# Local attention on one core: VectorE's key split moves ahead of the norm's statistics and of the recurrence's cell

## Chip, core and metric

One core of one Trainium2 chip. The metric is the device time of one execution in microseconds (us). The kernel before has a median of 1267.5 us in three runs (1266.44 to 1267.74).

## What is computed

A decoder of two layers over x of 32 sequences, 128 tokens, 128 features (f32). Each sublayer adds its result to x after a layer norm. In order: a latent attention with 16 heads, a local attention whose keys and values come from a second input, a gated recurrence over the 32 sequences, an attention with relative positions, a product with matrices chosen by an index, and a mixture of experts. The change lies in the local attention, which shares its stage with the recurrence:

```python
qp  = (q @ Wq).reshape(b, L, nh, dh) / math.sqrt(dh)      # q = layernorm(x); nh = 16, dh = 8
kvp = kv @ Wkv                                            # kv = the second input
ck_e = _extend(k.reshape(b, C, w, 1, dh))                 # chunks of w = 64: previous, own, next
attn = jnp.einsum('bcxhd,bzyode->bcxhey', cq, ck_e)       # the chunk axis of ck_e is summed
probs = jax.nn.softmax(attn, axis=-1)
out = ctx.reshape(b, L, dm) @ Wc
...
ft = sigmoid(xt @ wf.T + c @ uf.T + bf); it = sigmoid(...); gt = tanh(...)
c  = ft * c + it * gt                                     # the recurrence's cell
```

## The kernel before

The stage treats one unit, which is one sequence of 128 tokens, per body; `body_quads` (line 73) runs bodies 0 to 3, then a loop of four bodies per pass for b = 4 to 27, then bodies 28 to 31. Every engine has its own program of bodies in a fixed order, written by hand, and they meet only at semaphores (`then_inc` and `wait`). An engine takes its instructions in order: one that waits holds what stands behind it.

Body b works on several units at once: it finishes unit b - 1 (normalise, output, residual), weighs unit b, scores unit b + 1, prepares unit b + 2 (projection, split of queries and keys, first score) and norms unit b + 3. The recurrence runs beside it, three units behind: cell(b - 3), step_stats(b - 1).

Scores are taken in bf16 parts. The keys (k3T: both chunks and their sum, 192 columns) are split into three parts, laid out by partition:

- `key_top_1` (GpSimd, line 945, instruction L950) rounds the keys to bf16 into key_top;
- `key_rest_of` (VectorE, line 1239, L1241) takes the parts away that key_top holds already and writes key_rest;
- `key_top_2` (GpSimd, L955) rounds key_rest into key_top again;
- `key_stack` (VectorE, L1248) takes what is left and writes kstack, the stationary operand of the scores.

The four are chained by the semaphore B.ks, which each raises by one. GpSimd's body in this stage is, in this order, step_norm(b - 2) of the recurrence, query_parts(b + 2), key_top_1(b + 2), ln_rstd(b + 3) (L643, power -0.5 of the variance), key_top_2(b + 2).

The norm of unit b + 3 on VectorE is `ln_stats` (L498 statistics, L502 a memset, L503 aggregate, L506 vareps) and, later in the body, `ln_apply` (L648 xn), which needs GpSimd's rstd. The cell is three instructions (L1280, L1282, L1285). step_stats is L1272 and L1276. A row maximum (`largest`, L1256) reduces the scores of four heads that TensorE has just written (`score`, L2243); there is one space for them, so each score product waits for the maximum before it. place_max (L1264, L1266) puts the four maxima of a unit into the query stack.

TensorE's body is: score_turned 0 and 1 of unit b (L2263), score 1 of unit b + 1, state (L2294), score_sums, turn_out (L708), project, score 2, weigh 0 and 1, turn_attn (L623), turn_v, output (L633), score 3, turn_step, score_turned 2 and 3, turn_queries, score_sums, weigh 2, turn_again, weigh 3, score 0 of unit b + 2, inputs (L2288), turn_normed (L548). Score 0 of a unit waits for its kstack:

```python
if r == 0:
    wait(pe, B.qT, n + 1)
    wait(pe, B.ks, 4 * (n + 1))
wait(pe, B.mx, n * R + r)
```

ScalarE's body takes the exponentials, copies out of PSUM and squashes the gates. SP fetches one matrix per unit for a later stage, after TensorE's projection of that unit.

Of the kernel before, what the change touches and what calls it, by code (L numbers as in the profile page):

```python
# [43 lines left out]
def wait(eng, sem, count):  # L44

    if isinstance(count, int) and count <= 0:
        return
    eng.wait_ge(sem, count)  # L48
# [46 lines left out]
def decoder(nc, t, out):  # L95
    with ExitStack() as ctx:
# [397 lines left out]
        def ln_stats(dve, q, b, prev):  # L494

            prev = prev + q.base
            wait(dve, q.aggr, prev)
            dve.bn_stats(stats[:, :], X[:, at(b), :]).then_inc(q.stats, 1)  # L498
            wait(dve, q.stats, prev + 1)
            wait(dve, q.xn, prev)  # L500
            wait(dve, q.var, prev)
            dve.memset(carrier[0:1, :], 0.0)  # L502
            dve.bn_aggr(meanvar[:, :], stats[:, :]).then_inc(q.aggr, 1)  # L503
            wait(dve, q.aggr, prev + 1)
            wait(dve, q.rstd, prev)
            dve.tensor_scalar(vareps[:, :], meanvar[:, 1:2], LN_EPS, None, ALU.add).then_inc(q.var, 1)  # L506
# [128 lines left out]
        def residual_y(dve, q, n):  # L635
            wait(dve, q.y, n + 1)
            dve.tensor_tensor(X[:, at(n), :], X[:, at(n), :], q.y_space.unsqueeze(1), ALU.add)\
               .then_inc(q.x, 1)
# [6 lines left out]
        def ln_apply(dve, q, b, n):  # L645
            wait(dve, q.rstd, q.base + n + 1)
            wait(dve, q.xnT_ps, q.base + n)
            dve.tensor_scalar(xn[:, :, :], X[:, at(b), :], meanvar[:, 0:1], rstd[:, 0:1],  # L648
                              ALU.subtract, ALU.mult).then_inc(q.xn, 1)
# [61 lines left out]
        def normalise(dve, q, n):  # L711

            turned = q.out_bank[:, 0:R // 2 * S].rearrange("s (h k) -> s h k", h=H)
            wait(dve, q.oT_ps, q.first + n + 1)
            wait(dve, q.on, n)
            dve.reciprocal(recip[:, :].unsqueeze(2), turned[:, :, HD:HD + 1]).then_inc(q.rec, 1)
            wait(dve, q.rec, q.first + n + 1)
            wait(dve, q.attn_free, n)
            dve.tensor_tensor(attn[:, 0, :, :], turned[:, :, 0:HD], recip[:, :].unsqueeze(2).broadcast_to([S, H, HD]),
                              ALU.mult).then_inc(q.on, 1)  # L720
# [354 lines left out]
        def _(dve):  # L1075
# [156 lines left out]
            def cross_attention():  # L1232
                def key_sums(n, par):
                    wait(dve, B.kv, 2 * n + 1)
                    first, second = [k3T[:, par, c * 64:(c + 1) * 64].unsqueeze(1).broadcast_to([128, 2, 64]) for c in range(2)]
                    dve.scalar_tensor_tensor(out=k3T[:, par, BOTH:2 * BOTH].rearrange("s (c k) -> s c k", c=2), in0=first,
                                             scalar=one_rows[:, 0:1], in1=second, op0=ALU.subtract, op1=ALU.add).then_inc(B.kv, 1)

                def key_rest_of(n, par):
                    wait(dve, B.ks, 4 * n + 1)  # L1240
                    dve.scalar_tensor_tensor(out=key_rest[:, :], in0=key_top[:, :], scalar=consts[:, C_PARTS:C_PARTS + 1],  # L1241
                                             in1=k3T[:, par, 0:KEYS], op0=ALU.mult, op1=ALU.add).then_inc(B.ks, 1)

                def key_stack(n, four):
                    wait(dve, B.ks, 4 * n + 3)
                    wait(dve, B.s2, (n - 3) * R)
                    wait(dve, B.s2b, (n - 3) * 2)
                    dve.scalar_tensor_tensor(out=kstack[:, four, :], in0=key_top[:, :], scalar=consts[:, C_PARTS + 1:C_PARTS + 2],  # L1248
                                             in1=key_rest[:, :], op0=ALU.mult, op1=ALU.add).then_inc(B.ks, 1)

                def largest(n, par, r):

                    wait(dve, B.s, n * R + r + 1)
                    if r == 0:
                        wait(dve, B.nm, 2 * (n - 1))
                    dve.tensor_reduce(rowmax[:, par, PT * r:PT * r + PT].rearrange("s (h b) -> s b h", b=2), B.max_space,  # L1256
                                      AX.X, ALU.max, negate=True).then_inc(B.mx, 1)

                def place_max(n, par):

                    top, low = stacks[:, par, :, MAX_SLOT:MAX_SLOT + 1], stacks[:, par, :, MAX_SLOT + 1:MAX_SLOT + 2]
                    wait(dve, B.mx, (n + 1) * R)
                    wait(dve, B.qT_ps, n + 1)
                    dve.tensor_copy(top, rowmax[:, par, :].unsqueeze(2)).then_inc(B.nm, 1)  # L1264
                    wait(dve, B.nm, 2 * n + 1)
                    dve.tensor_tensor(low, rowmax[:, par, :].unsqueeze(2), top, ALU.subtract).then_inc(B.nm, 1)  # L1266

                def step_stats(n, par):
                    wait(dve, C.aggr, C.base + n)
                    wait(dve, B.x, n + 1)  # L1270
                    dve.sem_inc(k0.carry, 1)
                    dve.bn_stats(stats4[:, 0, :], X[:, at(n), :]).then_inc(C.stats, 1)  # L1272
                    wait(dve, C.stats, C.base + n + 1)
                    wait(dve, C.xn, C.base + n - 1)
                    dve.sem_inc(k0.carry, 1)
                    dve.bn_aggr(meanvar4[:, par, 0, :], stats4[:, 0, :]).then_inc(C.aggr, 1)  # L1276

                def cell(s):
                    wait(dve, C.f, s + 1)
                    dve.scalar_tensor_tensor(out=keep[:, :], in0=gates[:, 0, :], scalar=1.0, in1=cell2[:, :],  # L1280
                                             op0=ALU.add, op1=ALU.mult).then_inc(C.keep, 1)
                    dve.scalar_tensor_tensor(out=fresh[:, :], in0=gates[:, 1, :], scalar=1.0, in1=gates[:, 2, :],  # L1282
                                             op0=ALU.add, op1=ALU.mult).then_inc(C.fresh, 1)
                    wait(dve, C.fresh, s + 1)
                    dve.scalar_tensor_tensor(out=cell2[:, :], in0=keep[:, :], scalar=0.5, in1=fresh[:, :],  # L1285
                                             op0=ALU.mult, op1=ALU.add).then_inc(C.cell, 1)
# [70 lines left out]
                def body(b, four, left):  # L1357
                    par = four % 2
                    inside = not isinstance(b, int)
                    if left >= 1:  # L1360
                        largest(b + 1, 1 - par, 1)
                    if not inside and b < 4:
                        [prepare_positions, prepare_shift_rows, prepare_steps, prepare_biases][b]()
                    if inside or b > 0:
                        normalise(dve, B, b - 1)
                    if left >= 2:
                        key_sums(b + 2, par)
                    if left >= 1:
                        largest(b + 1, 1 - par, 2)
                    if inside or b > 0:  # L1370
                        residual_y(dve, B, b - 1)
                    if left >= 1:
                        largest(b + 1, 1 - par, 3)
                        place_max(b + 1, 1 - par)
                    if left >= 3:
                        ln_stats(dve, B, b + 3, b + 3)
                    if left >= 2:
                        key_rest_of(b + 2, par)
                    if inside or b > 2:
                        cell(b - 3)  # L1380
                    if left >= 2:
                        key_stack(b + 2, (four + 2) % 4)
                    if left >= 3:
                        ln_apply(dve, B, b + 3, b + 3)
                    if inside or b > 0:
                        step_stats(b - 1, 1 - par)
                    if left >= 2:
                        largest(b + 2, par, 0)
# [21 lines left out]
                place_max(0, 0)  # L1410
                largest(1, 1, 0)
                body_quads(dve, body)
                normalise(dve, B, NB - 1)
                cell(NB - 3)
# [1332 lines left out]
```

## Time and profile before

| what | value |
|---|---|
| median of 3 runs | 1267.5 us |
| the profiled execution, its own time | 1270.13 us |
| its span, first to last instruction | 1268.4 us |
| mean granted TensorE clock | 0.947 |
| PE busy | 1060.7 us (84%) |
| DVE busy | 920.6 us (73%) |
| ACT busy | 820.3 us (65%) |
| POOL busy | 594.3 us (47%) |

PE is TensorE (PEld its weight loads), DVE VectorE, ACT ScalarE, POOL GpSimd. L12 is line 12 of the kernel before. The profile shows one execution; times in a timeline are us from the start of its span. A row of the timeline gives the start, the duration, the engine, the line and what it writes and reads; in brackets the time that its engine stood idle before it and what released it. Instructions of one engine overlap by some hundredths of a us, since the next one starts while the one before still writes. The local attention's bodies run from about 306 to 650 us of the span.

### The profile page before, as it was taken

Reading aid. Unit: us, or ns where it says so; the run is one execution under the profiler, and the core shown is the slowest. Engines: PE = TensorE matmul, PEld = TensorE weight load, DVE = VectorE, ACT = ScalarE, POOL = GpSimd, SP = SyncE. Lnnn points to the kernel's source line nnn. Section 1 sums busy time; section 2 is a strip of 40 time slices with the busy share of each in tenths; the row PEclk is TensorE's granted clock in tenths of the full one; section 3 lists DMA queues with packets and bytes.
Section 4 is the critical chain, followed back from the end, with each engine's and each line's share of the span. In section 5 each row is a group of like instructions: output and inputs, shape, how many; then the busy total and the mean of one; then the engine's idle time right before and its main releaser. Section 6 shows DMA issues by size and latency. Waiting matters only on the chain. (4 is left out here: it accounts for less than half of the span.)

```text
span 1268.4 us, 39928 instructions
## 1 busy us (share of the span) xinstructions
PE 1060.7 (84%) x11897; PEld 697.3 (55%) x11897; DVE 920.6 (73%) x3418; ACT 820.3 (65%) x1705; POOL 594.3 (47%) x954
## 2 busy tenths in 40 slices
PE   3788888865788988898967688988897659999998
PEld 1455555542455555555543466666665536666665
DVE  3799999954777777777722488898888557777764
ACT  2699999953667777777742688888886323333331
POOL 6899999912333333333312476777777600000000
PEclk9899999995889999999988899999998779999999
DMA  7200000002100000000001588888886340000000
GB/s 198 64 11 9 10 9 8 2 12 59 33 9 8 6 6 6 6 6 6 7 14 52 175 244 234 249 245 246 246 251 192 104 133 9 10 9 8 8 10 17
DMA packets 109870, 93.04 MB, mean 73 GB/s; under 512 B 9378, under 2 KB 107939, under 8 KB 109523
## 3 DMA queue, kind: packets, MB, share of 16 engines
q1 hardware_dynamic: 108722, 91.43, 24.7%
q8 instruction: 46, 0.75, 0.2%
q10 hardware_dynamic: 1056, 0.48, 0.1%
q14 instruction: 46, 0.37, 0.1%
HBM read 53.87 MB, written 38.01 MB: 72 GB/s over the span
## 5 line engine op out<-in xcount | busy, mean ns | idle before, releaser
L905 POOL TENSOR_TENSOR rr<-ms_eps,minus_half 128x32 f32<-128x32 f32 x31 | 168.7, 5443 | 13.4 <-DVE ms_eps L1120 12.8
L601 PE MATMUL psum<-identb,stacks 128*128 128x128 bf16 x1800 | 139.8, 226 | 28.7 <-DVE stacks L594 12.1
L601 PEld LDWEIGHTS psum<-identb,stacks 128*128 128x128 bf16 x1800 | 111.9, 101 | 60.0 <-issue 19.5
L1449 DVE CUSTOM_DVE_ANT_0 summed<-psum,pos_score 128x128 f32<-128x128 f32 x512 | 118.0, 286 | 34.3 <-DMA pos_score<-skew 12.5
L1256 DVE TENSOR_REDUCE rowmax<-psum 128x4 f32<-128x768 f32 x128 | 122.8, 959 | 21.4 <-PE psum L2243 20.2
L2033 ACT ACTIVATE pos_rows<-psum 128x512 f32<-128x512 f32 x72 | 43.0, 597 | 136.6 <-PE psum L2623 129.0
L2481 PE MATMUL psum<-consts,summed 128*128 128x128 f32 x512 | 84.9, 290 | 38.1 <-DVE summed L1455 37.8
L1921 ACT ACTIVATE probsT<-psum 128x512 f32<-128x512 f32 x128 | 76.8, 600 | 53.6 <-PE psum L696 30.2
L1455 DVE TENSOR_TENSOR summed<-summed,topmost 128x512 f32<-128x512 f32 x128 | 94.0, 734 | 4.4 <-issue 0.3
L2481 PEld LDWEIGHTS psum<-consts,summed 128*128 128x128 f32 x512 | 59.7, 146 | 62.1 <-DVE summed L1455 49.5
L2647 PEld LDWEIGHTS psum<-w_down,pos_rows 128*128 128x128 f32 x576 | 74.2, 191 | 35.4 <-issue 25.0
L1159 DVE TENSOR_REDUCE rowmax<-psum 128x4 f32<-128x512 f32 x128 | 87.2, 685 | 7.5 <-PE psum L2112 7.0
L696 PE MATMUL psum<-probsT,values 128*32 128x128 f32 x2048 | 85.7, 284 | 6.6 <-ACT probsT L1726 4.2
L388 POOL TENSOR_TENSOR rstd<-vareps,minus_half 128x4 f32 (+1 forms) x8 | 8.7, 1093 | 175.6 <-DVE vareps L379 152.7
L1907 ACT ACTIVATE pos_rows<-psum 128x512 f32<-128x512 f32 x128 | 83.5, 652 | 3.3 <-PE psum L2435 3.1
L1816 ACT ACTIVATE probsT<-psum 128x512 f32<-128x512 f32 x128 | 69.6, 600 | 21.0 <-PE psum L2263 21.0
L2647 PE MATMUL psum<-w_down,pos_rows 128*128 128x128 f32 x576 | 77.4, 277 | 1.9 <-DVE pos_rows L1632 1.1
L2629 PE MATMUL psum<-summed,w_up 128*128 128x512 f32 x144 | 75.8, 608 | 0.0
L1726 ACT ACTIVATE probsT<-psum 128x512 f32<-128x512 f32 x128 | 70.5, 614 | 7.2 <-PE psum L2124 7.1
L2623 PE MATMUL psum<-summed,w_up 128*128 128x512 f32 x144 | 74.6, 600 | 0.0
L696 PEld LDWEIGHTS psum<-probsT,values 128*32 128x32 f32 x2048 | 48.4, 110 | 44.0 <-ACT probsT L1726 29.1
L608 ACT ACTIVATE qT<-psum 128x1024 bf16<-128x1024 bf16 x64 | 65.3, 1020 | 4.7 <-PE psum L601 3.1
(339 smaller groups left out, 2803.5 us busy)
## 6 DMA issues: line engine op xcount, KB each, us to landing
skew<-pos_rows SPq DMA_DIRECT2D x128, 258.0 KB, 3.4
pos_score<-skew SPq DMA_DIRECT2D x128, 256.0 KB, 3.8
ctxT<-in_ctx_dram SPq DMA_DIRECT2D x1, 2048.0 KB, 8.1
yT<-in_ctx_dram SPq DMA_DIRECT2D x32, 64.0 KB, 1.8
ctxT<-in_ctx_dram SPq DMA_DIRECT2D x32, 64.0 KB, 1.8
out_dram<-X SPq DMA_DIRECT2D x8, 256.0 KB, 2.3
hidden<-in_x_dram SPq DMA_DIRECT2D x27, 64.0 KB, 1.7
pos_rows<-in_ctx_dram SPq DMA_DIRECT2D x25, 64.0 KB, 1.9
```

Of the source, the lines that this page charges most:

```text
L601: last = pe.transpose(turned[:, t, :], stacks[:, which, 2 * t:2 * t + 2, :].rearrange("s h k -> s (h k)"), identb[:, :])
L696: last = pe.matmul(out_rows(q, r, p), v, probsT[:, r % 2, p, :], start=(r % 2 == 0), stop=(r % 2 == 1), skip_group_check=True)
L905: pool.tensor_tensor(out=rr[:, par, :], in0=ms_eps[:, :], in1=minus_half[:, :], op=ALU.pow).then_inc(A.rr, 1)
L1159: dve.tensor_reduce(rowmax[:, par, first:first + 2 * PT - 1:2], A.max_bank[r % 2].rearrange("s (p k) -> s p k", p=PT), AX.X, ALU.max, nega ...
L1256: dve.tensor_reduce(rowmax[:, par, PT * r:PT * r + PT].rearrange("s (h b) -> s b h", b=2), B.max_space, AX.X, ALU.max, negate=True).then_i ...
L1449: last = dve.tensor_tensor_reduce(summed[:, r % 2, p, :], P.score_bank[r % 2][:, p, :], pos_score[:, par, (r * PT + p) // SIDE, :, p % SID ...
L1455: dve.tensor_tensor(summed[:, r % 2, :, :], summed[:, r % 2, :, :], topmost[:, r % 2, :].unsqueeze(2).broadcast_to([S, PT, S]), ALU.subtra ...
L1907: act.activation(beside, P.pos_bank.rearrange("s (h e k) -> s h e k", e=SIDE, k=S), ACT.Copy).then_inc(P.es, 1)
L1921: act.activation(probsT[:, r % 2, :, :].rearrange("k p s -> k (p s)"), P.prob_bank[r % 2], ACT.Exp).then_inc(P.p, 1)
L2481: last = pe.transpose(P.prob_bank[r % 2][:, p * S:(p + 1) * S], summed[:, r % 2, p, :], ident)
L2629: pe.matmul(F.h3_bank[par], w_up3[:, k, :], x, start=True, stop=True).then_inc(F.h3, 1)
L2647: last = pe.matmul(F.y_bank[:, b * D:(b + 1) * D], hidden_a[:, par, b * S:(b + 1) * S], w_down[:, k, :], start=(k == 0 and b == 0), stop=( ...
```

## The change

Two steps in VectorE's body of this stage change places; nothing else does. key_rest_of(b + 2) goes from behind ln_stats(b + 3) to in front of it, and key_stack(b + 2) from behind cell(b - 3) to in front of it.

```diff
                     if left >= 1:
                         largest(b + 1, 1 - par, 3)
                         place_max(b + 1, 1 - par)
+                    if left >= 2:
+                        key_rest_of(b + 2, par)
                     if left >= 3:
                         ln_stats(dve, B, b + 3, b + 3)
                     if left >= 2:
-                        key_rest_of(b + 2, par)
+                        key_stack(b + 2, (four + 2) % 4)
                     if inside or b > 2:
                         cell(b - 3)
-                    if left >= 2:
-                        key_stack(b + 2, (four + 2) % 4)
                     if left >= 3:
                         ln_apply(dve, B, b + 3, b + 3)
```

`left` is the number of units behind b, so the statistics run in bodies 0 to 28 and the key split in bodies 0 to 29.

## Rows read from the trace of the kernel before

**Rows 1.** Busy time of each engine (instructions) in 50 us, granted clock, DMA share, GB/s

```profile
core 0: us, PE busy (x) PEld busy (x) DVE busy (x) ACT busy (x) POOL busy (x), PEclk, DMA share, GB/s
450.00:500.00 50.00, 44.40 (x542) 28.35 (x545) 37.52 (x107) 37.85 (x97) 18.74 (x46) 1.00 0.02 5
```

**Rows 2.** Timeline of VectorE, body 14, place_max to the first maximum

```profile
471.18 0.23 DVE L1266 TENSOR_TENSOR stacks<-rowmax,stacks 128x16 bf16<-128x16 f32 x1
471.32 0.29 DVE L498 BATCH_NORM_STATS2 stats<-X 128x6 f32 x1
...
471.87 0.15 DVE L506 TENSOR_SCALAR vareps<-meanvar 128x1 f32<-128x1 f32 x1
471.96 0.42 DVE L1241 SCALAR_TENSOR_TENSOR key_rest<-key_top,consts,k3T 128x192 f32<-128x192 bf16 x1
472.30 0.28 DVE L1280 SCALAR_TENSOR_TENSOR gates_and_keep<-gates_and_keep,cell 128x128 f32<-128x128 f32 x1
...
472.82 0.41 DVE L1285 SCALAR_TENSOR_TENSOR cell<-gates_and_keep,fresh 128x128 f32<-128x128 f32 x1
473.15 0.41 DVE L1248 SCALAR_TENSOR_TENSOR kstack<-key_top,consts,key_rest 128x192 bf16<-128x192 bf16 x1
473.49 0.34 DVE L648 TENSOR_SCALAR xn<-X,meanvar,rstd 128x128 f32 x1
...
474.20 0.18 DVE L1276 BATCH_NORM_AGGREGATE meanvar<-stats 128x2 f32<-128x6 f32 x1 [0.17 <-DVE stats L1272]
474.30 0.96 DVE L1256 TENSOR_REDUCE rowmax<-psum 128x4 f32<-128x768 f32 x1
```

**Rows 3.** Timeline of GpSimd in the same body

```profile
472.10 0.69 POOL L643 TENSOR_TENSOR rstd<-vareps,minus_half 128x1 f32<-128x1 f32 x1 [1.73 <-DVE vareps L506]
472.75 0.34 POOL L955 CAST key_top<-key_rest 128x192 bf16<-128x192 f32 x1
```

**Rows 4.** Who waited for whom, 400 to 600 us: total us, times, longest

```profile
DVE X L637 <- PE psum L633: 13.2, 19, 0.8
...
PE psum L2243 <- DVE kstack L1248: 8.8, 18, 0.7
...
PEld psum L2243 <- DVE rowmax L1256: 5.8, 15, 0.5
```

**Rows 5.** Timeline of VectorE, place_max and first maximum of bodies 12, 13, 15

```profile
449.87 0.23 DVE L1266 TENSOR_TENSOR stacks<-rowmax,stacks 128x16 bf16<-128x16 f32 x1
...
453.41 0.96 DVE L1256 TENSOR_REDUCE rowmax<-psum 128x4 f32<-128x768 f32 x1
...
460.66 0.23 DVE L1266 TENSOR_TENSOR stacks<-rowmax,stacks 128x16 bf16<-128x16 f32 x1
...
463.94 0.96 DVE L1256 TENSOR_REDUCE rowmax<-psum 128x4 f32<-128x768 f32 x1
...
481.54 0.23 DVE L1266 TENSOR_TENSOR stacks<-rowmax,stacks 128x16 bf16<-128x16 f32 x1
...
484.77 0.96 DVE L1256 TENSOR_REDUCE rowmax<-psum 128x4 f32<-128x768 f32 x1
```

**Rows 6.** Timeline of GpSimd and VectorE, body 0, which has no cell

```profile
317.44 0.65 POOL L643 TENSOR_TENSOR rstd<-vareps,minus_half 128x1 f32<-128x1 f32 x1 [2.16 <-DVE vareps L506]
318.05 0.34 POOL L955 CAST key_top<-key_rest 128x192 bf16<-128x192 f32 x1
318.43 0.42 DVE L1248 SCALAR_TENSOR_TENSOR kstack<-key_top,consts,key_rest 128x192 bf16<-128x192 bf16 x1 [0.74 <-POOL key_top L955]
```

**Rows 7.** Timeline of VectorE and GpSimd, body 29, which has no statistics

```profile
629.31 0.41 DVE L1241 SCALAR_TENSOR_TENSOR key_rest<-key_top,consts,k3T 128x192 f32<-128x192 bf16 x1
...
629.88 0.45 POOL L955 CAST key_top<-key_rest 128x192 bf16<-128x192 f32 x1 [1.59 <-DVE key_rest L1241]
...
630.39 0.40 DVE L1248 SCALAR_TENSOR_TENSOR kstack<-key_top,consts,key_rest 128x192 bf16<-128x192 bf16 x1
```

**Rows 8.** The two power instructions on one column: count, duration min/median/max in ns

```profile
L643 POOL TENSOR_TENSOR rstd<-vareps,minus_half x32: 555/689/692, 282.1 to 619.8; 128x1 f32<-128x1 f32 x32
...
L981 POOL TENSOR_TENSOR rstd<-vareps,minus_half x32: 569/570/571, 332.1 to 659.2; 128x1 f32<-128x1 f32 x32
```

## The prediction

> **What bounds the kernel now.** The change touches one stage only, the local attention of layer 0, whose VectorE program runs the same body 32 times. I first read the busy time by stretches, to see which engine could be the bound in that stage: in 50 us of its steady part TensorE is busy for 44.4 us, ScalarE for 37.85, VectorE for 37.5 and GpSimd for 18.7, at a full granted clock [rows 1]. No engine is full, so the shares don't say which wait ends last.
>
> So I read the timeline of VectorE over one body, the one with b = 14, and count from the start of the second instruction of place_max, which I call zero [rows 2]. From there VectorE has no gap worth the name up to the first row maximum of the next unit, 3.12 us later: the norm's statistics begin at 0.14 and end in vareps at 0.69, key_rest starts at 0.78, the cell at 1.12, kstack at 1.97, xn at 2.31, the maximum at 3.12. VectorE is the whole of this stretch.
>
> The timeline of GpSimd in the same body holds the point of the case [rows 3]. Its order is fixed: step norm, query parts, key_top_1, then the norm's rstd, then key_top_2. It waits 1.73 us for vareps, takes rstd at 0.92, and only behind that key_top_2 at 1.57, although key_rest was there at 1.20. kstack needs key_top_2, and arrives at it at 1.97 because the three cell instructions fill 0.85 us in between. The cell is the cover of the trip to GpSimd and back.
>
> The totals of who waited for whom show that what leaves this stretch late is late for all [rows 4]. TensorE's second product (score 1) is held by the first row maximum in 15 of 19 bodies, so TensorE has no slack there; and behind that product, in TensorE's order, stand the state, the output turn, the projection, score 2, two weighings, the attention turn and the output product, for which VectorE's residual waits 0.7 us in each body. After the residual come the last maximum, place_max, and the stretch begins again. That is a closed ring of about 10.6 us (449.87 to 481.54 is three turns of it [rows 5]). Whatever lengthens the stretch from place_max to the first maximum lengthens the body.
>
> **The change, part by part.** No instruction is added or taken away and no DMA is issued by a moved step. SP's fetches of this stage wait for TensorE's projections and bring data that is read two stages on; I cost them at nothing, and a fetch that started a few us late would still land before its reader. GpSimd's order is not touched.
>
> Part one, key_rest ahead of the statistics. key_rest would start at 0.14 (where the statistics start now) and holds VectorE for 0.34 (471.96 to 472.30). Its input key_top_1 is long there. The statistics then run 0.34 later: vareps at 0.14 + 0.34 + 0.55 = 1.03, where 0.55 is the way from L498 to L506 [rows 2]. That gains nothing for key_top_2: having key_rest early doesn't help, since GpSimd must serve rstd first, and rstd waits for vareps, which is now later.
>
> Part two, kstack ahead of the cell. The answer from GpSimd comes at: vareps 1.03, plus 0.23 to the start of rstd (471.87 to 472.10), plus the time from rstd to key_top_2, plus 0.38 from key_top_2 to kstack. The last is read where kstack did wait for GpSimd, in the first body (318.05 to 318.43) [rows 6]. From rstd to key_top_2 it is 0.65 in the body shown [rows 3]. But that rstd took 0.69 us beside key_rest, where the same operation on one column takes 0.56 to 0.57 with nothing of that kind beside it [rows 8]; after the change VectorE stands still meanwhile, so I take 0.13 off, 0.52, and keep 0.65 for the upper end. kstack starts at 1.03 + 0.23 + 0.52 + 0.38 = 2.16, so the keys' stack that the change puts earlier in the program comes 0.19 later in time.
>
> The Trainium skill, in "SBUF — State Buffer", section "Who interferes with whom", says that a VectorE instruction with two SBUF inputs, as key_rest, and a GpSimd instruction reading SBUF shut each other out for a whole instruction. By that rule rstd lost the 0.28 us that key_rest still ran (472.10 to 472.38), kstack would come at 2.01, and the sum below would be about 4 us smaller; the rows show a loss of 0.13, and the sum goes by them.
>
> Now the instructions queued behind kstack: the cell, xn, step_stats and the first maximum all stand behind that wait on VectorE, and TensorE's score 0, its turn of xn and score 1 wait for them. From kstack on, each step keeps its present length: 0.34 to the cell, 0.85 for the cell, 0.81 from xn to the maximum. The maximum starts at 2.16 + 0.34 + 0.85 + 0.81 = 4.16 against 3.12: 1.04 us later, which is just the idle time that VectorE gets between vareps and kstack. What is late next is the first maximum, and through it score 1.
>
> The loop holds four bodies, and they are not equal: the same distance is 3.54, 3.28, 3.12 and 3.23 us [rows 2, 5], a mean of 3.29. If what makes the other three longer carries over, each loses 1.04; if the new wait covers it all, they lose 4.16 - 3.29 = 0.87 on the mean. It lies partly ahead of kstack (covered) and partly behind (carried); I take the middle, 0.95. Bodies with statistics and a cell are b = 3 to 28, 26 of them: 26 x 0.95 = 24.7 us.
>
> The rest is small. Bodies 0 to 2 have no cell, and kstack waits for GpSimd already [rows 6]; vareps comes 0.34 later and rstd is about 0.09 shorter (0.65 to 0.56), 0.25 x 3 = 0.75. Body 29 has no statistics: key_rest to key_top_2 is 0.57, so kstack could start 0.95 behind key_rest instead of 1.08, with the cell then behind it instead of beside the trip [rows 7]: between 0 and 0.7, I take 0.25. Bodies 30 and 31 have neither. Sum: 24.7 + 0.75 + 0.25 = 25.7 us. The profiled execution took 1270.1 us and would take 1295.8; the median shown is 2.6 us below it, so 1293.2.
>
> **The rivals.** (a) Slack swallows the wait: no engine is full, a body of 10.6 us leaves VectorE some 2.6 us idle [rows 1], and 1 us of waiting could go there. The time stays 1267.5. Against it: that idle time lies behind the first maximum, in waits for TensorE, which itself waits for that maximum [rows 4]. Chance 0.05. The Trainium skill, in "Perfetto Trace Analysis", section "Identifying the Most-Contended Engine", points to the engine with the highest occupancy, TensorE being judged by its weight loads; by it ScalarE (76%) would be the one to look at, and a wait on VectorE (75%) would be nearly free.
>
> (b) Part is swallowed: the 0.7 us in which VectorE waits for the output product (13.2 us in 19 bodies) is set by work that started before the first maximum. Then 0.95 - 0.7 = 0.25 a body is left, 6.5 us, 1275 with the small terms. Against it: the output product stands behind score 1 in TensorE's order. Chance 0.06.
>
> (c) Faster: the ring closes over TensorE's score 0, which waits for kstack, and not over VectorE's own work. These waits sum to 8.8 us in 200 us, 0.47 a body [rows 4]. Should kstack really come early, with key_top_2 served right behind key_rest (0.57 + 0.38 after it, as in body 29 [rows 7]), they would go: 26 x 0.47 = 12 us, 1255. It decides only if key_top_2 doesn't stand behind rstd, and if the maximum starts on score 0's end. The profile speaks against both: key_top_2 comes with the end of rstd in the bodies read [rows 3, 6], and the maximum starts 0.10 us after VectorE's own aggregate [rows 2]. Chance 0.03.
>
> (d) Worse than forecast by the terms I shortened: rstd stays at 0.65 and all differences carry, 26 x (1.04 + 0.13) = 30.4, with the small terms 31.5 us, 1299. This is inside the forecast's case, as its upper bound; the lower is 0.87 a body with the first two of them giving little, some 21.5 us, 1289.
>
> **How the numbers follow.** About 0.2% (2.5 us) is what a measurement of this kernel can tell from no change. The forecast with its bounds has 0.86, (b) 0.06, (a) 0.05, (c) 0.03. Faster is (c), 0.03; same is (a), 0.05; slower is the forecast and (b), 0.92. The range takes the bounds 1289 to 1299 of the forecast, one microsecond above for the spread of runs, and some of the way to (b): 1284 to 1300.
>
> **What the changed profile would show.** Right: kstack idle about 1 us for GpSimd's key_top in every body of the loop, where now it waits only in bodies without a cell [rows 6]; rstd back at 0.56 to 0.57; kstack 2.1 to 2.3 us and the first maximum 4.1 to 4.6 us behind zero; the body 11.5 us in place of 10.6; TensorE's score 1 waiting over 1 us for the maximum; VectorE's waits for the output product and for the reciprocal as long as now. All other stages as before. The prediction is wrong if kstack's wait is there and the body doesn't grow (then (a) or (b), and the waits behind the maximum shrink), or if key_top_2 runs ahead of rstd and there is no wait.

## The result and the profile after

The changed kernel takes 1298.1 us, the median of four runs (1294.3 to 1301.3), against 1267.4 for the kernel before beside it: ratio 1.0234, with a 95% interval of 1.0213 to 1.0256. That is 30.7 us slower, where 25.7 was forecast. The profiled execution is the longest of the four, 1301.3 us; its span and mean clock, from the view of the cores:

```profile
core 0: 1299.5 us, clock 0.941
```

The timeline of VectorE over body 10 of the changed kernel, which has the same place in the loop's pass as body 14, from the second instruction of place_max (zero) to the first row maximum, answers to [rows 2]:

```profile
438.49 0.23 DVE L1266 TENSOR_TENSOR stacks<-rowmax,stacks 128x16 bf16<-128x16 f32 x1
438.60 0.42 DVE L1241 SCALAR_TENSOR_TENSOR key_rest<-key_top,consts,k3T 128x192 f32<-128x192 bf16 x1
438.93 0.29 DVE L498 BATCH_NORM_STATS2 stats<-X 128x6 f32 x1
...
439.48 0.15 DVE L506 TENSOR_SCALAR vareps<-meanvar 128x1 f32<-128x1 f32 x1
440.59 0.42 DVE L1248 SCALAR_TENSOR_TENSOR kstack<-key_top,consts,key_rest 128x192 bf16<-128x192 bf16 x1 [0.96 <-POOL key_top L955]
440.93 0.28 DVE L1280 SCALAR_TENSOR_TENSOR gates_and_keep<-gates_and_keep,cell 128x128 f32<-128x128 f32 x1
...
441.45 0.29 DVE L1285 SCALAR_TENSOR_TENSOR cell<-gates_and_keep,fresh 128x128 f32<-128x128 f32 x1
441.66 0.34 DVE L648 TENSOR_SCALAR xn<-X,meanvar,rstd 128x128 f32 x1
...
442.48 0.96 DVE L1256 TENSOR_REDUCE rowmax<-psum 128x4 f32<-128x768 f32 x1
```

And GpSimd in the same body, as [rows 3]:

```profile
439.71 0.55 POOL L643 TENSOR_TENSOR rstd<-vareps,minus_half 128x1 f32<-128x1 f32 x1 [2.05 <-DVE vareps L506]
440.21 0.34 POOL L955 CAST key_top<-key_rest 128x192 bf16<-128x192 f32 x1
```

key_rest is done at 0.53 us behind zero, but key_top_2 starts at 1.72, on the end of rstd. VectorE stands still for 0.96 us, kstack starts at 2.10 instead of 1.97, and the cell, which used to fill that time, comes behind it. The first maximum starts at 3.99 instead of 3.12.

The instructions of line 1248 in the changed kernel, and what their engine waited for, say that this happens with every unit; the two before the bodies are counted too:

```profile
L1248 DVE SCALAR_TENSOR_TENSOR kstack<-key_top,consts,key_rest x32: 417/418/419, 289.9 to 664.5; 128x192 bf16<-128x192 bf16 x32
its engine sat idle before it (us, times) until:
  POOL key_top L955: 32.5, 32
```

The totals of who waited for whom, of the changed kernel between 420 and 620 us (total us, times, longest), answer to [rows 4]:

```profile
PEld psum L2243 <- DVE rowmax L1256: 17.7, 17, 1.2
...
DVE X L637 <- PE psum L633: 13.3, 17, 1.5
...
PE psum L2243 <- DVE kstack L1248: 10.0, 16, 0.8
```

TensorE's weight load for score 1 now waits 1.04 us for the first maximum on the mean, and it does so in each body; before it was 0.39, in 15 of 19. These totals take in bodies in which TensorE's clock was low (below), and they lengthen every wait for TensorE. Four bodies without that, 9 to 12, give the waits behind the maximum more cleanly, first of the changed kernel (427.07 to 472.91 us):

```profile
DVE X L637 <- PE psum L633: 2.8, 4, 0.8
...
DVE recip L716 <- PE psum L708: 2.5, 4, 0.7
```

then of the kernel before, bodies 12 to 15 (449.87 to 492.20 us):

```profile
DVE X L637 <- PE psum L633: 2.8, 4, 0.8
...
DVE recip L716 <- PE psum L708: 2.5, 4, 0.7
```

VectorE waits for the output product and for the reciprocal as long as before. So nothing behind the maximum gave way.

Four undisturbed bodies of the loop, 12, 9, 10 and 11 in the order of places in a pass, take 11.66, 11.42, 11.24 and 11.52 us from zero to zero, a mean of 11.46, against 10.58 before: 0.88 a body. Over 26 bodies that is 22.9 us, and there is a second part. Bodies 4, 7, 14, 16, 22 and 24 are longer by another 2.6, 1.3, 1.4, 2.6, 1.4 and 2.6 us, 11.9 in all. The timeline of TensorE in body 14 shows one of them from score 0 on:

```profile
486.90 0.34 PE L2243 MATMUL psum<-kstack,qT 48*128 48x192 bf16 x4 [0.50 <-DVE kstack L1248]
...
489.33 0.34 PE L2243 MATMUL psum<-kstack,qT 48*128 48x192 bf16 x4 [0.79 <-DVE rowmax L1256]
489.60 1.47 PE L2294 MATMUL psum<-cell,uc 128*128 128x128 f32 x6
```

The same six products (L2294) take 0.94 us in body 10. The busy times and the granted clock (the last column but two) of the two stretches around that point:

```profile
core 0: us, PE busy (x) PEld busy (x) DVE busy (x) ACT busy (x) POOL busy (x), PEclk, DMA share, GB/s
488.00:489.60 1.60, 0.81 (x8) 0.24 (x7) 1.10 (x3) 1.34 (x4) 0.82 (x3) 1.00 0.00 0
489.60:492.00 2.40, 2.40 (x12) 1.74 (x11) 0.96 (x1) 0.43 (x2) 0.74 (x2) 0.55 0.00 0
```

TensorE had stood idle for 0.50 us ahead of score 0 and 0.79 us ahead of score 1, and from about 489.8 on its clock is at the lower of its two levels (1.2 instead of 2.4 GHz). In all six long bodies the clock falls at the same place, 5.2 to 5.6 us behind zero: in the wait for the first maximum or within 0.5 us of the start of score 1 behind it. Over 240 us of the stage (360 to 600) the same view gives a mean clock of 0.95 and TensorE busy for 200.47 us; for the same stretch of the kernel before it is 1.00 and 213.31 us.

From zero of body 0 to zero of body 30 the stage takes 356.8 us instead of 322.5, 34.3 more; the span is only 31.1 longer. The 3.2 us are won back behind the stage: from zero of body 30 to the end the changed kernel takes 626.1 us against 629.3, and its TensorE was at the lower clock for 72 us of that against 79. In the profiles of the seven runs below the same part takes 625.0 to 631.8 us, so such a difference needs no cause in the change; none was shown.

### The profile page after: what moved, and what is told of

It is laid out like the page before. It is cut to its first block and busy times, and to the rows that moved or that the text cites. A ratio compares the mean times of both kernels' runs of the same rounds, so it can differ in the third digit from the quotient of the medians.

```text
span 1299.5 us, 39912 instructions
## 1 busy us (share of the span) xinstructions
PE 1070.1 (82%) x11881; PEld 705.1 (54%) x11897; DVE 916.2 (71%) x3418; ACT 820.6 (63%) x1705; POOL 590.0 (45%) x954
## 5 line engine op out<-in xcount | busy, mean ns | idle before, releaser
L2243 PE MATMUL psum<-kstack,qT 48*128 48x192 bf16 x512 | 46.3, 262 | 42.4 <-DVE rowmax L1256 25.1
```

## The experiments

All times are medians, and each ratio is against runs of the kernel before on the same chip. The first four runs shared one chip, the last three another.

**GpSimd's order.** If key_top_2 is held only by GpSimd's fixed order, the change should do no harm once key_top_2 goes first.

```diff
+                    if left >= 2:
+                        key_top_2(b + 2)
                     if left >= 3:
                         ln_rstd(pool, B, b + 3)
-                    if left >= 2:
-                        key_top_2(b + 2)
```

> The changed kernel, with GpSimd's key_top_2 ahead of the norm's rstd in its body. Theory (the keys' second rounding stands behind rstd, and VectorE waits for that trip without cover): kstack no longer waits, it starts about 1.1 us behind zero instead of 2.1 to 2.4, the first maximum starts 3.1 to 3.5 us behind zero as in the kernel before, and the time is 1262 to 1270. Rival (having the cell behind kstack is slow by itself, whatever GpSimd's order): the time stays above 1290.

Measured: 1264.7 us, ratio 0.9976 (0.9957 to 0.9995). VectorE and GpSimd in body 14 of this run, by the timeline of each:

```profile
465.43 0.23 DVE L1266 TENSOR_TENSOR stacks<-rowmax,stacks 128x16 bf16<-128x16 f32 x1
465.54 0.42 DVE L1241 SCALAR_TENSOR_TENSOR key_rest<-key_top,consts,k3T 128x192 f32<-128x192 bf16 x1
...
466.42 0.15 DVE L506 TENSOR_SCALAR vareps<-meanvar 128x1 f32<-128x1 f32 x1
466.61 0.44 DVE L1248 SCALAR_TENSOR_TENSOR kstack<-key_top,consts,key_rest 128x192 bf16<-128x192 bf16 x1
...
468.52 0.96 DVE L1256 TENSOR_REDUCE rowmax<-psum 128x4 f32<-128x768 f32 x1
```

```profile
466.12 0.35 POOL L955 CAST key_top<-key_rest 128x192 bf16<-128x192 f32 x1 [1.51 <-DVE key_rest L1241]
466.65 0.55 POOL L643 TENSOR_TENSOR rstd<-vareps,minus_half 128x1 f32<-128x1 f32 x1 [0.18 <-DVE vareps L506]
```

key_top_2 now runs beside the statistics, kstack starts at 1.18 without a wait, and the maximum at 3.09, as before the change. VectorE's order is that of the changed kernel, so having the cell behind kstack is not slow by itself; the whole loss hung on the trip to GpSimd behind rstd. kstack is 0.8 us earlier than in the kernel before, and yet the four bodies of a pass (12 to 15) gain only 0.09 us on the mean (10.57, 10.41, 10.33 and 10.65 us): the maximum still comes when VectorE is through with its own work.

**One half of the change at a time**, with GpSimd's order as it was.

```diff
+                    if left >= 2:
+                        key_rest_of(b + 2, par)
                     if left >= 3:
                         ln_stats(dve, B, b + 3, b + 3)
-                    if left >= 2:
-                        key_rest_of(b + 2, par)
```

> The kernel before with key_rest alone ahead of the statistics; the cell still stands ahead of kstack. Theory: vareps comes 0.3 us later and so does GpSimd's answer, but the cell covers the trip but for 0.1 to 0.2 us; kstack 2.1 to 2.3 us behind zero in every body, 26 bodies by 0.05 to 0.15, 1269 to 1272. Rival (the loss of the change comes from the statistics standing later): over 1280.

```diff
+                    if left >= 2:
+                        key_stack(b + 2, (four + 2) % 4)
                     if inside or b > 2:
                         cell(b - 3)
-                    if left >= 2:
-                        key_stack(b + 2, (four + 2) % 4)
```

> The kernel before with kstack alone ahead of the cell; key_rest still stands behind the statistics. Theory: the cover is gone, kstack waits some 0.65 us for GpSimd, the first maximum starts 3.9 to 4.3 us behind zero, about 0.7 us later than before: 26 x 0.7 = 18 us, and up to 10 more where TensorE's clock falls, 1285 to 1296. Rival (the loss of the change comes from the statistics standing later): under 1272.

Measured: key_rest alone 1274.0 us, ratio 1.0047 (1.0026 to 1.0068), 2 us above what was expected; kstack alone 1288.9 us, ratio 1.0158 (1.0135 to 1.0180). Body 14 of each, kstack on VectorE's timeline, first with key_rest alone moved, zero at 472.34:

```profile
473.92 0.29 DVE L1285 SCALAR_TENSOR_TENSOR cell<-gates_and_keep,fresh 128x128 f32<-128x128 f32 x1
474.45 0.42 DVE L1248 SCALAR_TENSOR_TENSOR kstack<-key_top,consts,key_rest 128x192 bf16<-128x192 bf16 x1 [0.24 <-POOL key_top L955]
```

then with kstack alone moved, zero at 479.55:

```profile
481.51 0.42 DVE L1248 SCALAR_TENSOR_TENSOR kstack<-key_top,consts,key_rest 128x192 bf16<-128x192 bf16 x1 [0.74 <-POOL key_top L955]
```

The cell covers all but 0.24 us of the trip in the one, and nothing of it in the other, where kstack waits 0.74 us. The bodies grow by 0.19 and 0.73 us on the mean. The statistics standing later, the rival's cause, cost 5 us; the lost cover costs most, 20 us. With kstack alone moved, the clock fell in three bodies too (4, 12 and 20), again 5.5 to 5.9 us behind zero.

**The clock.** If the long bodies come from TensorE's idle time, work that fills it should take them away. Three products that nobody reads go ahead of score 1, into a bank whose content is dead; the output is that of the changed kernel.

```diff
                     if left >= 1:
+                        for _ in range(3):
+                            pe.matmul(B.head_bank.rearrange("s (p k) -> s p k", p=PT), identb[:, :],
+                                      identb[:, :].unsqueeze(1).broadcast_to([128, PT, 128]), start=True, stop=True)
                         score(b + 1, 1 - par, next_four, 1)
```

> The changed kernel with three matmuls of 512 columns more on TensorE in each body, in the gap ahead of score 1, into a bank whose content is dead; their results are used by nothing. Theory (of the 31 us some 8 to 12 come from TensorE's granted clock, which fell in six bodies of the profiled run since TensorE idles there longer): the clock stays at 2.4 GHz from body 4 to 28, no body is longer than 11.8 us, and the time falls to 1289 to 1293, with runs closer together. Rival (the long bodies have another cause, or the filling itself costs its 0.65 us a body): 1297 or more.

Measured: 1292.4 us, ratio 1.0188 (1.0159 to 1.0216). TensorE's timeline in body 14 of this run, and busy times and clock over 240 us:

```profile
484.17 0.82 PE L2322 MATMUL psum<-identb 128*128 128x512 bf16 x3
485.03 0.34 PE L2243 MATMUL psum<-kstack,qT 48*128 48x192 bf16 x4
485.30 0.94 PE L2294 MATMUL psum<-cell,uc 128*128 128x128 f32 x6
```

```profile
360.00:600.00 240.00, 212.26 (x2423) 128.94 (x2422) 162.71 (x461) 167.36 (x440) 81.31 (x207) 1.00 0.02 6
```

The gap ahead of score 1 is filled, the clock stays at its upper level, and no body from 5 to 28 is over 11.8 us (body 4 is 11.92). Three of the four bodies of a pass keep their growth (0.87 to 0.89 us), so two separate costs are seen: the wait, and the clock that falls in some bodies because of it. In the profiles of the other six kernels of this case, in which no score waits more than 0.6 us for a maximum, the clock does not fall between bodies 4 and 28 either. The filling costs something itself, 0.18 us in every fourth body and 0.75 in body 29. The intervals of the two ratios just overlap (1.0213 and 1.0216 are their ends), so the profiles show the effect of the clock more plainly than the medians do; the runs were not closer together, as was expected of them.

**What bounds the stretch.** GpSimd's order alone, on the kernel before, as in the first diff:

> The kernel before, VectorE's order untouched, with GpSimd's key_top_2 ahead of the norm's rstd. Theory (in the kernel before the cell already covers the trip to GpSimd): kstack starts behind the cell as before, the body stays at 10.5 to 10.6 us, 1264 to 1270. Rival (GpSimd's order costs the kernel before as well, and the gain seen with it in the changed kernel needs no change on VectorE): 1262 or less.

Measured: 1265.2 us, ratio 0.9989 (0.9969 to 1.0010), no change that can be told; kstack stays behind the cell, at 1.87 to 2.13. Then step_stats, which nothing on the ring waits for, behind the first maximum: once on the changed kernel with the GpSimd order, once on the kernel before.

```diff
-                    if inside or b > 0:
-                        step_stats(b - 1, 1 - par)
                     if left >= 2:
                         largest(b + 2, par, 0)
+                    if inside or b > 0:
+                        step_stats(b - 1, 1 - par)
```

> The changed kernel with GpSimd's key_top_2 ahead of rstd, and besides with step_stats behind the first maximum on VectorE. Theory (the ring runs through VectorE's stretch from place_max to the first maximum, so what leaves the stretch shortens the body until score 0 or TensorE's order sets the start): the first maximum starts 2.6 to 2.9 us behind zero, the second 0.2 to 0.4 earlier than in the run with the GpSimd order alone, 26 x 0.3 = 8 us, 1254 to 1260. Rival (the stretch is not the bound once kstack comes early): 1264 or more.

> The kernel before with step_stats alone behind the first maximum on VectorE. Theory: the stretch is shorter by up to 0.56 us, but score 0 waits for kstack behind the cell (kstack 2.0 to 2.2, its product done 0.8 later), so the first maximum starts 2.8 to 3.1 behind zero and 0.2 to 0.4 a body are gained, less than with kstack early: 1257 to 1263. Rival (the stretch is not the bound): 1266 to 1270.

Measured: 1255.7 us, ratio 0.9907 (0.9873 to 0.9940), and 1260.4 us, ratio 0.9950 (0.9930 to 0.9970). The first of them is faster than both kernels of this case. VectorE in its body 14, and TensorE's score 0 there:

```profile
464.19 0.23 DVE L1266 TENSOR_TENSOR stacks<-rowmax,stacks 128x16 bf16<-128x16 f32 x1
...
466.96 0.96 DVE L1256 TENSOR_REDUCE rowmax<-psum 128x4 f32<-128x768 f32 x1 [0.17 <-PE psum L2243]
467.84 0.28 DVE L1272 BATCH_NORM_STATS2 stats<-X 128x6 f32 x1
...
468.44 0.96 DVE L1256 TENSOR_REDUCE rowmax<-psum 128x4 f32<-128x768 f32 x1
```

```profile
466.58 0.34 PE L2243 MATMUL psum<-kstack,qT 48*128 48x192 bf16 x4 [0.31 <-ACT qT L608]
```

The maximum starts at 2.77, and now it does wait for score 0, which waits for ScalarE's copy of the queries. The mean body is 10.23 us; without the early kstack (the run on the kernel before) it is 10.38. So kstack's early start is worth 0.15 us a body in these two profiles, while the intervals of the two ratios just overlap.

## Why the prediction was right, and where its sum was off

**The mechanism** was the one forecast: kstack later in time though earlier in the program, the cell no longer a cover, the maximum late, and the whole ring with it. Most of its signs are there: the wait in every body, rstd back at 0.55, score 1 held for over 1 us, and no wait behind the maximum giving way. Three are off: of the four places in a pass kstack starts at 2.37 in one (2.1 to 2.3 was forecast), the first maximum at 3.99 in another (4.1 to 4.6), and the time behind the stage was not as before. Rivals (a) and (b) are out: the waits that were to swallow the loss are as long as they were. With (a) falls the estimate by occupancy that was set beside (a): ScalarE at 76% did not set the time, and a wait on VectorE at 75%, 1.08 us a body on the mean of bodies 9 to 12, made the body 0.88 us longer.

**Rival (c)** was half put to the test by GpSimd's new order: kstack did come early, at 1.18, and TensorE's wait for it went, but a body gained 0.09 us and not the 0.47 that the rival priced. The ring closes over VectorE's own work, as the prediction said; only when step_stats leaves the stretch does score 0 become the bound.

**The price per body** was 0.95, the middle between 0.87 and 1.04, and came out at 0.88. The four first maxima start at 4.42, 4.17, 3.99 and 4.11 us behind zero, each 0.87 to 0.89 later than before, so what makes the other three bodies longer carried over whole and not by half; by the prediction's own sum that would have been 1.04 in each. Two terms made it less, so that 0.95 came near by two errors of opposite sign. kstack was forecast at 2.16 and starts at 2.10. The other is a shorter cell: from its third instruction to the next took 0.33 us in [rows 2] and takes 0.21 here. In the kernel before, that instruction (0.41 us) ran beside key_top_2 on GpSimd, now it stands alone (0.29). In body 14 it met the last 0.27 us of key_top_2. The run with GpSimd's new order on the kernel before bears this out: there it meets only the last 0.18 us, takes 0.31, and kstack comes 0.09 earlier (1.88). The prediction took this relief for rstd and forgot that VectorE gets one as well. The rule of the Trainium skill ("SBUF — State Buffer", "Who interferes with whom") names both engines as losers of such a meeting, and the trace agrees; a loss for the rest of the other's instruction, 0.28 us for rstd, is not what it shows: rstd fell from 0.69 to 0.55, and the cell's instruction lost 0.12 of 0.27 and 0.02 of 0.18.

**The missing term** is the clock. The first part of the prediction read a full granted clock and carried it on as given, without a price for the idle time that the change puts on TensorE. It fell in six bodies of the profiled run, for 11.9 us, and so the sum of 25.7 stands against 30.7. The parts lie on both sides: 22.9 measured for the 26 bodies against 24.7 forecast, and 11.9 against nothing, less 3.2 outside the stage. The small terms, 1.0 in the forecast, were of no weight; bodies 0 to 2 together grew by 0.2, body 29 by 0.1. These parts make 31.9 against 31.1 in the span, and most of what is over is body 3, which grew by 0.2 only. That 1298.1 lies inside the range is in part luck: its upper end was built from a slow rstd, which did not come, and from a wait that carries over whole, which did, but not from the clock.

## What to carry to other kernels

Before a step is moved ahead in one engine's order, follow its input into the order of the engine that makes it: a result is early only if the producer is free to make it early, and here a one-column rstd stood in front. Work that stands between an issue and the wait for its answer is a cover; whoever moves the wait ahead of it pays the whole trip, once per body. And where the bound is a ring of waits through several engines, look for work that nothing on the ring needs, and put it where the ring waits for another engine.

## What the runs showed of the hardware

TensorE's clock fell to its lower level though no single gap in front of it was longer than about 1 us (1.05 us in body 4, the longest): in body 14 it had idled 0.50 and 0.79 us, with matmuls between. With the second gap filled it did not fall in that run, nor did it between bodies 4 and 28 of the kernel before. Nor did it in the run with key_rest alone moved, where a gap of 0.97 us stands ahead of score 0 in every fourth body. It fell in 6 of 26 bodies with the same four patterns of waits, at a price of 1.3 to 2.6 us each. Which body it hits is left open. So is how much this differs from run to run, since one run of the changed kernel was profiled: its four runs lie 7 us apart, but 23 runs of the kernel before on one chip lie 12 us apart as well.
